# Edge sort of a fused four-layer GNN: one-hots laid out with the edge tile innermost and compared in bfloat16

## The chip, the cores and the metric

One core of one Trainium2 chip runs the whole program. The metric is the device time of one execution in microseconds (us); lower is better. Given here are the median of three executions and, beside it, one further execution taken under the hardware profiler, from which all rows come.

## The reference, cut to what matters

Four graph layers run one after the other on 3125 nodes with 128 features and 50000 edges; the edges are sorted by destination, not by source.

```python
edge_index = jnp.stack([src, dst])
deg = jnp.maximum(jax.ops.segment_sum(jnp.ones(dst.shape), dst, num_segments=3125), 1.0)
h = relu(layernorm(x)); x = x + L0_gnn(h, edge_attr_16, ..., edge_index)   # three GCN layers
h = relu(layernorm(x)); x = x + L1_gnn(h, edge_index, ...)                 # sum of |h[dst] - h[src]|, "sage"
h = relu(layernorm(x)); x = x + L2_gnn(h, edge_index, ...)                 # messages by an MLP, "mlp"
h = relu(layernorm(x)); x = x + L3_gnn(h, deg ** -0.5, rel_emb, ..., src, dst, edge_type_500)   # "rel"
```

Each layer gathers rows by `src`, and sums into rows by `dst`. The kernel does this with one-hot matrices on TensorE, so it first has to know which edge goes from which block of 128 nodes to which other one.

## The kernel before

Nodes lie in NB = 25 blocks of 128. For each destination block b a window of JT = 18 tiles of 128 edges is read (edge = tile j, partition p); a window holds all edges of its block and some of its neighbours'. `kw` holds six float32 fields for each edge of each window. Its field KEY is 32 times the destination block plus the source block. The fields SLO and DLO are the low seven bits of source and destination, plus one.

The **edge sort** puts the edges of each destination block into buckets by source block, one bucket being up to 128 slots. It is a loop over 25 blocks (`over_blocks`: block 0, a rolled loop of two blocks a turn, and the last two), double buffered by the parity of the block. For block b:

- VectorE, `buckets_of` (L901): `ohs[p, j, s]` is 1 where the key equals 32 b + s. It is a 128 x 450 comparison of `iota` with KEY, inputs float32, output bfloat16. It is issued one block ahead.
- TensorE, `prefix` (L1682, L1684): one matmul with a triangular matrix and 17 with a matrix of ones, over 450, 425, 400, ... 25 columns, which leave in PSUM how many edges of the same bucket come before each edge. Moving operand and PSUM output are contiguous runs.
- GpSimd, `make_values` (L637): two products of `ohs` with SLO and DLO, 128 x 450 each, into `vals`.
- VectorE, `sort_block`: product of `ohs` and the counts in PSUM (L916), a reduction over s that gives `rank` (L919), and the slot one-hot `ohr[p, j, k]`, 1 where rank equals k (L922, 128 x 2304, inputs float32, output bfloat16).
- TensorE, `slots` (L1694): 18 matmuls, one for each tile j, stationary `ohr[:, j, :]` (128 columns), moving `vals[:, j]` (50 columns).
- VectorE, `column` (L909): subtracts one from the 128 x 50 result in PSUM; GpSimd, `keep_column` (L646): copies it to `slotc`; TensorE, `turn_rows` (L1702): transposes it; ScalarE (L1352) evicts it.

The order on each engine is written out by hand, with counted semaphores between them. VectorE: L901 of block b+1, then L916, L919, L922 of block b, then L909 of block b-1. TensorE: prefix of b+1, slots of b, transpose of b-1. GpSimd: the two products of b, then the copy of b-1. TensorE's prefix of b+1 waits for `ohs` of b+1; L916 of b waits for prefix of b; slots of b waits for `ohr` and `vals` of b; L909 of b waits for slots of b.

Ahead of the loop VectorE makes constants (`iota` from an integer table at L776, then the chain to `starts`), and layer norm statistics of x (L884 on); then it has nothing to do until the windows have come by DMA and ScalarE has evicted the last of them into `kw` (L1346). Behind the loop VectorE counts the filled slots and makes a flag, SyncE stores the sorted rows, and the edge stage (L942, L957, L1724 and on) starts.

Of the kernel before, what the change touches and what calls it, by code (L numbers as in the profile page):

```python
# [8 lines left out]
BF16 = mybir.dt.bfloat16  # L9
F16 = mybir.dt.float16  # L10
F32R = mybir.dt.float32r
ALU = mybir.AluOpType
ACT = mybir.ActivationFunctionType
AX = mybir.AxisListType
# [9 lines left out]
NB = -(-N // 128)  # L24
# [7 lines left out]
JT = 18  # L32
# [4 lines left out]
FIELDS = 6  # L37
WG = 6
WGROUPS = -(-NB // WG)
KEY, SLO, DLO, DST, TKEY, TCODE = range(FIELDS)  # L40
KW = FIELDS * JT
# [22 lines left out]
def build(nc, x_in, src_in, dst_in, typ_in, srcrow_in, dstrow_in, dstgrp_in, ea_in, w_in, w1_in, rows_in, cols_in,  # L64
          rel_in, relblk_in, out):
    ctx = ExitStack()
    with ctx:
# [3 lines left out]
        def sem(name):  # L71
            return ctx.enter_context(nc.semaphore(name))

        def sems(name, n):
            return [sem(f"{name}{k}") for k in range(n)]
# [20 lines left out]
        iota = sb("iota", [128, NP])  # L96
# [5 lines left out]
        ident_b, lower_b, ones_b = (sb(n, [128, 128], BF16) for n in ("ident_b", "lower_b", "ones_b"))  # L102
        kw = sb("kw", [128, NB * KW])
# [10 lines left out]
        G0, Q0, W0, T0 = 0, 4800, 9600, 16000  # L114
# [8 lines left out]
        def cut(first, *shape, dt=F32, parts=128):  # L123
            n = 1
            for k in shape:
                n *= k
            words = n // 2 if dt == BF16 else n
            v = area[0:parts, first:first + words]
            if dt != F32:
                v = v.bitcast(dt)  # L130
            if len(shape) == 2:
                return v.rearrange("p (a b) -> p a b", a=shape[0])
            if len(shape) == 3:
                return v.rearrange("p (a b c) -> p a b c", a=shape[0], b=shape[1])
            return v
# [20 lines left out]
        der_t = [cut(T0 + CW * 4 + 768 * k, FIELDS, 128) for k in range(len(TCH))]  # L156
        idx_i = cut(W0 + 3968, 3, TILES, dt=I32)

        ohs = [cut(225 * k, JT, NB, dt=BF16) for k in range(2)]
        vals = [cut(450 + 450 * k, JT, 2, NB, dt=BF16) for k in range(2)]  # L160
        ohr = [cut(1350 + 1152 * k, JT, 128, dt=BF16) for k in range(2)]
        m32 = cut(3654, JT, NB)
        rank = cut(4104, JT)
        filled = cut(4200, NB, NB)
        stage = [cut(4830 + 25 * k, 2 * NB, dt=BF16) for k in range(2)]
        slotr = cut(T0 + CW * 6, NB, 128, dt=BF16, parts=2 * NB)
# [29 lines left out]
        ps = ctx.enter_context(nc.psum_tensor("ps", [128, 4096], F32))  # L196
# [3 lines left out]
        chain_s, mm_s, flat_out, flag_made, passed = (sem(n) for n in (  # L200
            "chain_s", "mm_s", "flat_out", "flag_made", "passed"))
        norm_s, root_x, side_made, win_in = sem("norm_s"), sem("root_x"), sem("side_made"), sems("win_in", WGROUPS)
        kw_t, kw_c, der_s, der_c = sem("kw_t"), sem("kw_c"), sem("der_s"), sem("der_c")
        store, stored, full = sem("store"), sem("stored"), sem("full")
        pe_n, act_n, dve_n, pool_n = sem("pe_n"), sem("act_n"), sem("dve_n"), sem("pool_n")
# [2 lines left out]
        s_ohs, s_pre, s_mul, s_rank, s_ohr, s_val, s_slot, s_col, s_row, s_rowc, rows_out, s_keep = (sem(n) for n in (  # L208
            "s_ohs", "s_pre", "s_mul", "s_rank", "s_ohr", "s_val", "s_slot", "s_col", "s_row", "s_rowc", "rows_out", "s_keep"))
# [406 lines left out]
        def _(pool):  # L616
# [16 lines left out]
            def make_values(b, par, nth, last):  # L633
                pool.wait_ge(s_ohs, after(b))
                pool.wait_ge(s_slot, after(b, back=2))
                for k, f in ((0, SLO), (1, DLO)):
                    ins = pool.tensor_tensor(vals[par][:, :, k, :], ohs[par],  # L637
                                             kw[:, bass.ds(b * KW + f * JT, JT)].unsqueeze(2).to_broadcast([128, JT, NB]),
                                             ALU.mult)
                ins.then_inc(s_val, 1)  # L640
                if not is_first(b):
                    keep_column(b - 1, 1 - par)
# [107 lines left out]
        def _(dve):  # L750
# [39 lines left out]
            link(dve.tensor_scalar(small[:, 2, :], small[:, 1, :], float(EP - WE), None, ALU.min))  # L790
            link(dve.tensor_copy(starts[:, :], small[0:1, 2, :]))
            assert links[0] == START_CHAIN

            def step(ph, name, ins):
                tick("dve", ph, name, ins)
# [87 lines left out]
            for b in range(NB):  # L883
                last = dve.bn_stats(stats_x[:, b, :], x[:, b, :])  # L884
# [12 lines left out]
            def buckets_of(b, par):  # L897
                dve.wait_ge(s_val, after(b, back=2))
                dve.wait_ge(s_mul, after(b, back=2))
                dve.wait_ge(s_pre, after(b, back=2))  # L900
                dve.tensor_tensor(ohs[par], iota[:, bass.ds(b * 32, NB)].unsqueeze(1).to_broadcast([128, JT, NB]),  # L901
                                  kw[:, bass.ds(b * KW + KEY * JT, JT)].unsqueeze(2).to_broadcast([128, JT, NB]),
                                  ALU.is_equal).then_inc(s_ohs, 1)

            def column(b, par):
# [6 lines left out]
            def sort_block(b, par, nth, last):  # L912
                if not last:
                    buckets_of(b + 1, 1 - par)
                dve.wait_ge(s_pre, after(b))
                dve.tensor_tensor(m32, ohs[par], ps[:, 512 * par:512 * par + JT * NB].rearrange("p (j s) -> p j s", s=NB),  # L916
                                  ALU.mult).then_inc(s_mul, 1)
                dve.wait_ge(s_mul, after(b))
                dve.tensor_reduce(rank, m32, AX.X, ALU.add).then_inc(s_rank, 1)  # L919
                dve.wait_ge(s_rank, after(b))  # L920
                dve.wait_ge(s_slot, after(b, back=2))
                dve.tensor_tensor(ohr[par], iota[:, 0:128].unsqueeze(1).to_broadcast([128, JT, 128]),  # L922
                                  rank.unsqueeze(2).to_broadcast([128, JT, 128]), ALU.is_equal).then_inc(s_ohr, 1)
                if not is_first(b):
                    column(b - 1, 1 - par)

            dve.wait_ge(kw_c, 2 * WGROUPS)
            buckets_of(0, 0)
            over_blocks(dve, sort_block)
            column(NB - 1, 0)  # L930
# [694 lines left out]
        def _(pe):  # L1625
# [51 lines left out]
            def prefix(b, par):  # L1677
                at_ps = 512 * par
                pe.wait_ge(s_ohs, after(b))
                pe.wait_ge(s_mul, after(b, back=2))  # L1680
                flat_ones = ohs[par].rearrange("p j s -> p (j s)")
                pe.matmul(ps[:, at_ps:at_ps + JT * NB], lower_b[:, :], flat_ones, start=True, stop=False, skip_group_check=True)  # L1682
                for d in range(1, JT):
                    last = pe.matmul(ps[:, at_ps + d * NB:at_ps + JT * NB], ones_b[:, :], flat_ones[:, 0:(JT - d) * NB],  # L1684
                                     start=False, stop=(d == JT - 1), skip_group_check=True)
                last.then_inc(s_pre, 1)

            def slots(b, par):
                at_ps = 1024 + 512 * par
                pe.wait_ge(s_ohr, after(b))  # L1690
                pe.wait_ge(s_val, after(b))
                pe.wait_ge(s_col, after(b, back=2))
                for j in range(JT):
                    last = pe.matmul(ps[:, at_ps:at_ps + 2 * NB], ohr[par][:, j, :],  # L1694
                                     vals[par][:, j, :, :].rearrange("p a s -> p (a s)"), start=(j == 0), stop=(j == JT - 1))
                last.then_inc(s_slot, 1)

            def turn_rows(b, par):
# [423 lines left out]
```

## Time and profile before

| | us |
|---|---|
| median of 3 executions | 2435.55 |
| lowest and highest | 2435.29, 2437.02 |
| the profiled execution, device time | 2430.07 |
| its span, first to last instruction | 2428.3 |
| sort loop in it, from the first L901 to the first L942 | 61.84 to 195.72 |
| TensorE busy, share of the span | 1991.9, 82% |
| VectorE busy | 1548.1, 64% |
| ScalarE busy | 874.8, 36% |
| GpSimd busy | 423.2, 17% |

In the profile, PE is TensorE's matmuls, PEld its weight loads, DVE is VectorE, ACT ScalarE, POOL GpSimd, SPq SyncE's DMA queue; "area" is one large tile in which most named tiles lie. Busy time is that of instructions, and waits inside of an instruction count as busy. PEclk is the clock granted to TensorE as a share of 2.4 GHz. A row of the windows view gives the stretch and its length, then the busy us (and instructions) of PE, PEld, DVE, ACT and POOL, then PEclk, the DMA engines' share and GB/s. The sort loop is 5.5% of the span, and its busiest engine isn't the busiest of the whole.

### The profile page before, as it was taken

To read this page: it belongs to the slowest core of one execution; us is meant where nothing else is said; L and a number is where in the kernel's file an instruction comes from. 1 tells how busy PE (TensorE), PEld (TensorE's weight loads), DVE (VectorE), ACT (ScalarE), POOL (GpSimd) and SP (SyncE) were. 2 spreads that over 40 slices of the span, in tenths; PEclk is the share of its full clock that TensorE was granted. 3 is DMA by queue.
4 is the path that set the end of the run, shared out by engine and by line. 5 is a ranking of instruction groups with operands and counts; after the bars stand their busy time and mean duration, and the time that the engine had idled before them with its cause. 6 is when DMAs were issued, how large, how long until landed. Compare 5 with 4: busy or idle time off the path is not lost. (4 is left out here: it accounts for less than half of the span.)

```text
span 2428.3 us, 46543 instructions
## 1 busy us (share of the span) xinstructions
PE 1991.9 (82%) x16909; PEld 1382.5 (57%) x16988; DVE 1548.1 (64%) x3313; ACT 874.8 (36%) x1466; POOL 423.2 (17%) x326
## 2 busy tenths in 40 slices
PE   1768999999929999995988888857999986466797
PEld 1444555555515555664777777656898873233354
DVE  3996766676742434365777777556888865699701
ACT  2004555555520211234666666453323224211000
POOL 0441111111101211122555555410000000000000
PEclk6888999999969999997999999978999997699999
DMA  4001111111147655542333333113444420100063
GB/s 132 3 0 40 65 59 59 58 58 58 65 63 221 201 182 186 180 128 58 97 97 97 96 97 95 52 33 102 131 130 128 127 91 16 67 0 0 14 187 112
DMA packets 157799, 217.43 MB, mean 90 GB/s; under 512 B 14499, under 2 KB 110478, under 8 KB 157234
## 3 DMA queue, kind: packets, MB, share of 16 engines
q1 hardware_dynamic: 157619, 214.97, 29.1%
q8 instruction: 120, 1.97, 0.3%
q14 instruction: 60, 0.49, 0.1%
HBM read 179.49 MB, written 35.44 MB: 89 GB/s over the span
## 5 line engine op out<-in xcount | busy, mean ns | idle before, releaser
L1888 PE MATMUL ps<-area 128*128 128x128 bf16 x7500 | 475.8, 220 | 17.4 <-DVE area L1107 17.3
L1888 PEld LDWEIGHTS ps<-area 128*128 128x128 bf16 x7500 | 426.7, 98 | 60.0 <-issue 51.7
L1816 PE MATMUL ps<-area 128*128 128x128 bf16 (+1 forms) x2934 | 409.0, 299 | 58.6 <-DMA area<-a_d 48.3
L1484 ACT ACTIVATE msg<-ps 128x512 fp32r<-128x512 f32 x471 | 277.8, 596 | 289.0 <-PE ps L1888 275.8
L1816 PEld LDWEIGHTS ps<-area 128*128 128x128 bf16 x3000 | 232.6, 98 | 232.3 <-issue 59.1
L1917 PE MATMUL ps<-msg,ohseg 128*128 128x512 f32 (+1 forms) x1250 | 294.9, 357 | 69.3 <-POOL msg L715 44.1
L1118 DVE SCALAR_TENSOR_TENSOR msg<-ps,msg 128x512 fp32r<-128x512 f32 x314 | 214.9, 684 | 181.2 <-ACT msg L1484 181.1
L1735 PE MATMUL ps<-area 128*128 128x385 f32 x900 | 326.7, 503 | 0.0
L715 POOL TENSOR_TENSOR msg<-area,msg 128x512 fp32r<-128x512 f32 (+1 forms) x157 | 228.6, 1456 | 228.9 <-ACT area L1490 227.4
L957 DVE TENSOR_TENSOR area<-iota_b,slotc 128x640 bf16<-128x640 bf16 x250 | 190.6, 819 | 116.3 <-PE ps L1744 116.2
L1735 PEld LDWEIGHTS ps<-area 128*128 128x128 f32 x900 | 161.4, 190 | 156.4 <-issue 63.7
L1917 PEld LDWEIGHTS ps<-msg,ohseg 128*128 128x128 f32 x1250 | 189.6, 189 | 99.8 <-issue 59.4
L1129 DVE TENSOR_TENSOR ohseg<-iota,slotc 128x512 fp32r<-128x512 f32 (+3 forms) x350 | 216.2, 626 | 0.0
L1250 DVE TENSOR_SCALAR area<-iota_h,kw 128x512 bf16<-128x512 f16 (+1 forms) x900 | 191.5, 289 | 0.4 <-PE ps L2038 0.4
L1364 ACT ACTIVATE area<-ps 128x1536 f32<-128x1536 f32 (+1 forms) x125 | 165.5, 1324 | 27.4 <-PE ps L1724 23.0
L1107 DVE TENSOR_SCALAR area<-area,iota_p 128x1024 bf16<-128x1024 bf16 x314 | 163.5, 521 | 5.5 <-DMA area<-rows_mlp 4.0
L1371 ACT ACTIVATE area<-ps 128x640 bf16<-128x640 f32 x125 | 87.9, 703 | 193.5 <-PE ps L1744 193.5
L2038 PE MATMUL ps<-area 128*128 128x512 bf16 x437 | 108.5, 384 | 44.4 <-DVE area L1250 43.7
L654 POOL COPY deg<-area 128x1 f32 (+1 forms) x25 | 50.7, 2027 | 441.7 <-ACT area L1377 441.7
L1724 PE MATMUL ps<-w,area 17*128 17x384 f32 x900 | 117.1, 540 | 4.2 <-issue 2.7
L2038 PEld LDWEIGHTS ps<-area 128*128 128x128 bf16 x450 | 40.3, 99 | 105.0 <-DVE area L1250 61.7
L1645 PE MATMUL ps<-wts,area 128*128 128x128 f32 x350 | 63.3, 352 | 42.7 <-DVE lns_n L823 11.9
(182 smaller groups left out, 1876.6 us busy)
## 6 DMA issues: line engine op xcount, KB each, us to landing
area<-a_d SPq DMA_DIRECT2D x100, 800.0 KB, 4.5
area<-rows_sage SPq DMA_DIRECT2D x156, 256.0 KB, 3.3
area<-rows_mlp SPq DMA_DIRECT2D x156, 256.0 KB, 3.3
a_d<-area SPq DMA_DIRECT2D x25, 800.0 KB, 3.5
e_d<-area SPq DMA_DIRECT2D x25, 192.0 KB, 3.4
tab_a<-area SPq DMA_DIRECT2D x15, 320.0 KB, 2.4
acc<-e_d SPq DMA_DIRECT2D x15, 320.0 KB, 4.9
area<-ea_in SPq DMA_DIRECT2D x50, 42.5 KB
```

The costliest lines, as they stand in the source:

```text
L715: pool.tensor_tensor(msg[u % 3][:, 0:n, 3, :], far_off[u % 2][:, 0:n, :], msg[u % 3][:, 0:n, 2, :].bitcast(F32), ALU.subtract).then_inc(b_ ...
L957: ins = dve.tensor_tensor(oha[f][:, a, :, :].rearrange("p b k -> p b k"), iota_b[:, :].unsqueeze(1).to_broadcast([128, CB, 128]), slotc[:, ...
L1107: dve.tensor_scalar(ohT_flat[u % 3][:, 0:256 * n], rb[u % ROWBUFS][:, 0:256 * n], iota_p[:, 0:1], None, ALU.is_equal).then_inc(b_oht[p], 1)
L1118: dve.scalar_tensor_tensor(out=msg[u % 3][:, 0:n, 1, :], in0=z_bank(u, n).rearrange("p (q f) -> p q f", f=D), scalar=0.0, in1=msg[u % 3][: ...
L1129: ins = dve.tensor_tensor(ohseg[u % 3][:, j:j + n, :], iota[:, 0:128].unsqueeze(1).to_broadcast([128, n, 128]), at_slots.to_broadcast([128 ...
L1250: ins = dve.tensor_scalar(dst[:, j, :], iota_h[:, 0:width], kw[:, bass.ds(b * KW + (field * JT + g * TT + j), 1)], None, ALU.is_equal)
L1364: act.activation(zr[f][:, 0:n, 0:384], zps[:, 0:n, :], ACT.Relu).then_inc(e_relu, 1)
L1484: act.activation(msg[u % 3][:, 0:n, k, :], z_bank(u, n).rearrange("p (q f) -> p q f", f=D), func)\
L1735: last = pe.matmul(ps[:, 2048:2433], oh[par][:, j, :], zr[f][:, r, :], start=(g == 0 and r == 0), stop=(g == GROUPS - 1 and r == 1))
L1816: last = pe.matmul(ps[:, at_ps + k:at_ps + k + width], parts[:, q * CB + s, part, :], ring[r][:, s, k:k + width], start=(q == 0 and s == 0 ...
L1888: last = pe.matmul(z_bank(u)[:, 128 * j:128 * j + 128], ohT[u % 3][:, j, side_of, :], parts(b, s)[:, part, :], start=(opens and part == 0 ...
L1917: last = pe.matmul(sum_bank(b, 128 * n), ohseg[u % 3][:, j, :], msg[u % 3][:, j, 0:n, :].rearrange("p a f -> p (a f)"), start=(s == 0), st ...
```

## The change

The one-hots of the sort are stored with the tile j innermost: `ohs[p, s, j]`, `vals[p, a, s, j]`, `ohr[p, k, j]`, and `m32[p, s, j]`. `rank` becomes bfloat16. Two tables are new, both bfloat16: `iota_jt[p, k, j]` holds k for every j (2304 elements, made once ahead of the layer norm statistics), and `keys_b[p, b, j]` holds KEY minus 32 b (450 elements, made once when `kw` is complete). A semaphore `keyed` guards both. The comparison L901 then reads `iota_jt` and a row of `keys_b` that is repeated over s; L922 reads `iota_jt` and `rank` repeated over k; in both the innermost 18 elements are adjacent in inputs and output, where before one input of each was a single element repeated. The reduction reads `m32` with a step of 25 rows' place, that is 18 float32. On TensorE the 17 accumulating prefix matmuls read and write 25 runs of 18-d elements in place of one run, and slots reads its weights `ohr[:, :, j]` and its moving operand with a step of 18 bfloat16 elements (36 bytes).

```diff
-        ohs = [cut(225 * k, JT, NB, dt=BF16) for k in range(2)]
-        vals = [cut(450 + 450 * k, JT, 2, NB, dt=BF16) for k in range(2)]
-        ohr = [cut(1350 + 1152 * k, JT, 128, dt=BF16) for k in range(2)]
-        m32 = cut(3654, JT, NB)
-        rank = cut(4104, JT)
+        ohs = [cut(225 * k, NB, JT, dt=BF16) for k in range(2)]
+        vals = [cut(450 + 450 * k, 2, NB, JT, dt=BF16) for k in range(2)]
+        ohr = [cut(1350 + 1152 * k, 128, JT, dt=BF16) for k in range(2)]
+        m32 = cut(3654, NB, JT)
+        rank = cut(4104, JT, dt=BF16)
+        keys_b = cut(4880, NB, JT, dt=BF16)
+        iota_jt = cut(W0 + 1088, 128, JT, dt=BF16)
...
-                    ins = pool.tensor_tensor(vals[par][:, :, k, :], ohs[par],
-                                             kw[:, bass.ds(b * KW + f * JT, JT)].unsqueeze(2).to_broadcast([128, JT, NB]),
+                    ins = pool.tensor_tensor(vals[par][:, k, :, :], ohs[par],
+                                             kw[:, bass.ds(b * KW + f * JT, JT)].unsqueeze(1).to_broadcast([128, NB, JT]),
                                              ALU.mult)
...
+            dve.tensor_copy(iota_jt, iota[:, 0:128].unsqueeze(2).to_broadcast([128, 128, JT])).then_inc(keyed, 1)
...
-                dve.tensor_tensor(ohs[par], iota[:, bass.ds(b * 32, NB)].unsqueeze(1).to_broadcast([128, JT, NB]),
-                                  kw[:, bass.ds(b * KW + KEY * JT, JT)].unsqueeze(2).to_broadcast([128, JT, NB]),
+                dve.tensor_tensor(ohs[par], iota_jt[:, 0:NB, :], keys_b[:, bass.ds(b, 1), :].to_broadcast([128, NB, JT]),
                                   ALU.is_equal).then_inc(s_ohs, 1)
...
-                dve.tensor_tensor(m32, ohs[par], ps[:, 512 * par:512 * par + JT * NB].rearrange("p (j s) -> p j s", s=NB),
+                dve.tensor_tensor(m32, ohs[par], ps[:, 512 * par:512 * par + JT * NB].rearrange("p (s j) -> p s j", j=JT),
                                   ALU.mult).then_inc(s_mul, 1)
                 dve.wait_ge(s_mul, after(b))
-                dve.tensor_reduce(rank, m32, AX.X, ALU.add).then_inc(s_rank, 1)
+                with nc.allow_low_precision(reason="one term of each sum is not zero, and ranks over 256 match nothing"):
+                    dve.tensor_reduce(rank, m32.rearrange("p s j -> p j s"), AX.X, ALU.add).then_inc(s_rank, 1)
...
-                dve.tensor_tensor(ohr[par], iota[:, 0:128].unsqueeze(1).to_broadcast([128, JT, 128]),
-                                  rank.unsqueeze(2).to_broadcast([128, JT, 128]), ALU.is_equal).then_inc(s_ohr, 1)
+                dve.tensor_tensor(ohr[par], iota_jt, rank.unsqueeze(1).to_broadcast([128, 128, JT]),
+                                  ALU.is_equal).then_inc(s_ohr, 1)
...
             dve.wait_ge(kw_c, 2 * WGROUPS)
+            block_key = iota[:, 0:32 * NB].rearrange("p (b k) -> p b k", k=32)[:, :, 0:1]
+            dve.tensor_tensor(keys_b, kw[:, :].rearrange("p (b f j) -> p b f j", f=FIELDS, j=JT)[:, :, KEY, :],
+                              block_key.to_broadcast([128, NB, JT]), ALU.subtract).then_inc(keyed, 1)
+            dve.wait_ge(keyed, 2)
...
-                flat_ones = ohs[par].rearrange("p j s -> p (j s)")
-                pe.matmul(ps[:, at_ps:at_ps + JT * NB], lower_b[:, :], flat_ones, start=True, stop=False, skip_group_check=True)
+                ranks = ps[:, at_ps:at_ps + JT * NB].rearrange("p (s j) -> p s j", j=JT)
+                pe.matmul(ranks, lower_b[:, :], ohs[par], start=True, stop=False, skip_group_check=True)
                 for d in range(1, JT):
-                    last = pe.matmul(ps[:, at_ps + d * NB:at_ps + JT * NB], ones_b[:, :], flat_ones[:, 0:(JT - d) * NB],
+                    last = pe.matmul(ranks[:, :, d:JT], ones_b[:, :], ohs[par][:, :, 0:JT - d],
                                      start=False, stop=(d == JT - 1), skip_group_check=True)
...
-                    last = pe.matmul(ps[:, at_ps:at_ps + 2 * NB], ohr[par][:, j, :],
-                                     vals[par][:, j, :, :].rearrange("p a s -> p (a s)"), start=(j == 0), stop=(j == JT - 1))
+                    last = pe.matmul(ps[:, at_ps:at_ps + 2 * NB].rearrange("p (a s) -> p a s", a=2), ohr[par][:, :, j],
+                                     vals[par][:, :, :, j], start=(j == 0), stop=(j == JT - 1))
```

## Rows read from the trace of the kernel before

**Rows 1.** Windows view: the sort, and the edge stage's begin.
```profile
62.00:190.00 128.00, 88.16 (x917) 60.78 (x918) 121.55 (x124) 6.24 (x23) 56.04 (x74) 0.81 0.00 2
196.00:640.00 444.00, 431.78 (x2275) 228.18 (x2275) 304.49 (x274) 246.07 (x271) 47.92 (x22) 0.99 0.16 59
```
**Rows 2.** Timeline, one block of the loop: start us, us, engine, line, operation.
```profile
144.78 0.20 DVE L909 TENSOR_SCALAR area<-ps 128x50 bf16<-128x50 f32 x1
144.90 0.61 DVE L901 TENSOR_TENSOR area<-iota,kw 128x450 bf16 x1
144.99 0.63 PE L1694 MATMUL ps<-area 128*128 128x50 bf16 x18 [2.35 <-DVE area L909]
145.14 0.45 POOL L646 COPY slotc<-area 128x50 bf16 x1 [2.70 <-DVE area L909]
145.55 1.83 POOL L637 TENSOR_TENSOR area<-area,kw 128x450 bf16<-128x450 bf16 x2
146.08 0.62 DVE L919 TENSOR_REDUCE area<-area 128x18 f32<-128x450 f32 x1
146.73 3.07 DVE L922 TENSOR_TENSOR area<-iota,area 128x2304 bf16<-128x2304 f32 x1
```
**Rows 3.** The same timeline: L922 without GpSimd beside it, third, and last.
```profile
72.05 2.56 DVE L922 TENSOR_TENSOR area<-iota,area 128x2304 bf16<-128x2304 f32 x1
76.49 3.08 DVE L922 TENSOR_TENSOR area<-iota,area 128x2304 bf16<-128x2304 f32 x1
186.18 3.28 DVE L922 TENSOR_TENSOR area<-iota,area 128x2304 bf16<-128x2304 f32 x1
```
**Rows 4.** The same timeline: a prefix at full clock, and at half.
```profile
139.82 0.63 PE L1694 MATMUL ps<-area 128*128 128x50 bf16 x18 [0.68 <-DVE area L922]
140.64 0.36 PE L1682 MATMUL ps<-area,lower_b 128*128 128x450 bf16 x1
140.83 1.80 PE L1684 MATMUL ps<-area,ones_b 128*128 128x425 bf16 x17
62.56 0.54 PE L1682 MATMUL ps<-area,lower_b 128*128 128x450 bf16 x1 [1.18 <-ACT kw L1346]
62.89 3.40 PE L1684 MATMUL ps<-area,ones_b 128*128 128x425 bf16 x17
```
**Rows 5.** Groups by line on VectorE: us in all, mean ns | idle before.
```profile
L916 DVE TENSOR_TENSOR area<-area,ps 128x450 f32<-128x450 bf16 x25 | 15.2, 610 | 3.3 <-PE ps L1684 3.3
L957 DVE TENSOR_TENSOR area<-iota_b,slotc 128x640 bf16<-128x640 bf16 x250 | 190.6, 819 | 116.3 <-PE ps L1744 116.2
L777 DVE TENSOR_SCALAR area<-area 125x25 int32<-125x25 int32 x1 | 0.2, 184 | 0.0
L790 DVE TENSOR_SCALAR small<-small 128x25 f32<-128x25 f32 x1 | 0.2, 179 | 0.0
```
**Rows 6.** One line's instructions on GpSimd: duration ns min/median/max.
```profile
L637 POOL TENSOR_TENSOR area<-area,kw x50: 934/938/1189, 62.6 to 186.1; 128x450 bf16<-128x450 bf16 x50
```
**Rows 7.** Groups by line of TensorE's weight loads, bfloat16 and float32.
```profile
L1694 PEld LDWEIGHTS ps<-area 128*128 128x128 bf16 x450 | 14.2, 100 | 41.6 <-DVE area L909 22.5 <-DVE area L922 19.1
L1735 PEld LDWEIGHTS ps<-area 128*128 128x128 f32 x900 | 161.4, 190 | 156.4 <-issue 63.7 <-ACT area L1377 6.0
```
**Rows 8.** Groups on VectorE that stand for the two new tables.
```profile
L776 DVE CAST iota<-area 128x3200 f32<-128x3200 int32 x1 | 1.8, 1827 | 0.0
L1262 DVE TENSOR_TENSOR kw<-kw,iota 128x450 f32<-128x450 f32 x1 | 0.6, 629 | 0.7 <-DVEq L356 0.7
```
**Rows 9.** Timeline ahead of the loop and at its begin.
```profile
27.98 9.72 ACT L1337 ACTIVATE side<-x,area 128x128 f32<-128x128 f32 x25 [1.33 <-DVE area L895]
37.61 0.74 ACT L1346 ACTIVATE kw<-ps 128x432 f32<-128x432 f32 x2
45.42 0.77 ACT L1346 ACTIVATE kw<-ps 128x432 f32<-128x432 f32 x2 [7.07 <-PE ps L1674]
61.84 1.16 DVE L901 TENSOR_TENSOR area<-iota,kw 128x450 bf16<-128x450 f32 x2 [33.89 <-ACT kw L1346]
```

More of the change, by code:

```diff
@@ L202, in build @@
         norm_s, root_x, side_made, win_in = sem("norm_s"), sem("root_x"), sem("side_made"), sems("win_in", WGROUPS)
+        keyed = sem("keyed")
         kw_t, kw_c, der_s, der_c = sem("kw_t"), sem("kw_c"), sem("der_s"), sem("der_c")
```

## The prediction

> **What bounds the kernel now.** I read the windows view first, to find the engine of this stage. Over the whole span PE is the busiest engine, but in the sort (62 to 190 us) DVE is busy 121.55 of 128.00 us, PE 88.16 and POOL 56.04 [rows 1]. Only this stage is touched, and the edge stage behind it starts when its flag is made, so what the loop loses or gains goes to the end one for one. The stages behind run the same instructions.
>
> Next, the timeline of one block [rows 2]. DVE's five instructions stand end to start: L909 at 144.78, L901 at 144.90, L916 at about 145.43, L919 at 146.08, L922 at 146.73. From the third L922 (76.49) to the last (186.18) [rows 3] there are 22 blocks, 109.69 / 22 = 4.99 us each; over all 24 intervals, from 67.64, the mean is 118.54 / 24 = 4.94 us.
>
> One thing is hidden in DVE's busy time. L922 takes 2.56 us when POOL is idle and 3.07 to 3.08 us in the steady loop [rows 3]. In the block shown, L922 starts at 146.73, POOL's two products run from 145.55 to 147.38 and L922 ends at 149.80, 2.42 us behind them [rows 2]; 2304 elements at 1 per 0.96 GHz cycle are 2.40 us. So L922 begins to stream only when POOL has ended: it waits about 0.5 us inside of its own record. L916 and L919 lie beside the same products and keep the 0.61 and 0.62 us of 450 elements [rows 2, 5]. The real cycle of a block is therefore: L909, L901, POOL's copy behind it (0.45 us, 0.23 alone, so held by L901 in the same way), the two products (1.83 us), the streaming of L922, the next L909. With 0.12 + 0.61 + 0.04 + 1.83 + 2.42 less 0.08 of overlap it gives 4.94 us, the step from 144.78 to 149.72.
>
> PE is not in this cycle. At full clock slots and prefix take from 139.82 to 142.63, 2.81 us with the transpose between [rows 4]; at half clock (block 0) prefix alone is 3.73 us from 62.56 to 66.29, against 1.99 at full clock. The granted clock in the stage is 0.81 [rows 1].
>
> **The change part by part.**
>
> *L922.* Its inputs become bfloat16 and its innermost 18 elements adjacent. The trace has no all-bfloat16 two-input instruction of this shape. The bounds: one element per cycle, as L957, which is all bfloat16 with one input repeated innermost and takes 819 ns for 640 elements, 1 per cycle and 0.15 us [rows 5]; and half of the streaming, 1.20 us in place of 2.40. I take two per cycle: what differs from L957 is just the repeated innermost element, and the change puts the repetition on the outer dimension. Gain 1.20 us a block; alone it would be 1.36 us long.
> The Trainium skill ("Vector Engine (DVE) Microarchitecture Reference", section 5.1) says that a two-source instruction with 16-bit operands takes two elements a cycle if each has a step of one innermost, that a row read again and again keeps this, and that one element read again runs at one per cycle. By this rule L957 is slow for the reason named and the new L922 takes 1.36 us; L957's 819 ns agrees, and no row shows the fast half.
>
> *L901.* The same step for 450 elements: 0.61 us falls by 0.23 to 0.38 us. It stands ahead of POOL's copy and products, so the 0.23 us is on the cycle. Its bound is no gain.
>
> *L916 and L919.* L916 reads PSUM and float32 and stays at 0.61 us. L919 now reads with a step of 72 bytes. L777 reads 25 words at a step of 64 bytes in 184 ns, L790 25 adjacent ones in 179 [rows 5]: 0. The upper bound is its streaming twice, 0.47 us more; L922 waits about 0.5 us for POOL where this would lie, so this too is hidden, and costs 0.47 us a block only if that cover is gone.
>
> *POOL's products.* Same count, 25 rows of 18 in place of 18 of 25, and a float32 row in place of a repeated element. I take the median 938 ns [rows 6]. Bounds: none saved, and the longest of them, 1189 ns, which is 0.50 us a block.
>
> *Prefix on PE.* The columns are the same, in 25 short runs. Below: 0. I take 5%, 0.1 us, for odd run lengths. Above, as if each column cost two: the half-clock row, 3.73 us for 1.99 [rows 4].
> The Trainium skill ("Advanced Engine Details and Errata", PSUM Cachelines) states that any non-contiguous access slows matmuls significantly, and that every two consecutive elements should be adjacent for best throughput; here all runs but those of a single element have such pairs. The first half speaks against this change and is a rival below. No row of this trace has a strided matmul.
>
> *Slots on PE.* Weights and moving operand come with a step of 36 bytes. A pair of load and matmul now takes 0.63 / 18 = 35 ns [rows 4]; a load's record is 100 ns, most of it overlapped [rows 7]. Bounds: 0, and every load at the full 190 ns of a float32 one, 155 ns more a pair, 2.8 us a block. Between these I take a doubled load pace, 26 ns more a pair, 0.47 us, the bfloat16 row being the nearest. PE's sequence is then 2.81 + 0.47 + 0.10 = 3.38 us at full clock.
>
> *The two tables.* `iota_jt` lies between 1.36 us (two per cycle, as the cast L776, 3200 elements in 1827 ns [rows 8]) and the 2.56 us of 2304 elements at one per cycle [rows 3]. It moves the statistics and ScalarE's 9.72 us of L1337 back, and so the first L1346, from 37.61 to 40.2 us at most; the next was due at 45.42 [rows 9], so it is hidden. DVE itself idles 33.89 us ahead of 61.84. Without this cover it would cost 1.4 to 2.6 us once. `keys_b` waits for the last window and delays all: L1262, 629 ns [rows 8], and the wait behind it, 0.1: +0.73 us. Bounds 0.5 and 1.0.
>
> **The sum.** Steady block: 4.99 - 1.20 - 0.23 = 3.56 us, set by POOL's products and L922; PE's 3.38 us fit under it. 22 blocks: 109.7 becomes 78.3, gain 31.4. The first two intervals are 118.54 - 109.69 = 8.85 us now. They have no wait for POOL but PE starts at half clock (prefix of block 0 is 3.7 us); I take 4.0 us each, gain 0.8. Behind the last L922: it ends 1.2 us earlier, slots costs 0.47 more, gain 0.7. Ahead: -0.73, and 0.2 for the first prefix. In all 31.4 + 0.8 + 0.7 - 0.93 = 32.0 us. The profiled execution would fall from 2430.07 to 2398.1 us. The median stands 5.5 us above it, with the same work, so I subtract from the median: 2403.5 us.
>
> **The clock.** PE now idles up to 2.35 us a block between prefix and slots and its clock falls and rises within the stage (0.81). With PE busy over 90% of a shorter block I expect the level of the edge stage, 0.99 at 97% busy [rows 1]. At half clock all through, PE's sequence would be near 5 us (1.7 for prefix, some 0.3 for slots more), and little would be gained.
>
> **The rivals.**
> - *PE becomes the bound, still faster.* Loads or moving reads with a step cost four times the pace (116 ns a pair for 35): 2.81 + 1.46 + 0.1 = 4.37 us a block, 24 x (4.94 - 4.37) = 14 us gained: 2422 us. For: nothing shows a strided operand on PE, and slack is only 0.18 us. Against: float32 loads with twice the bytes exist at 190 ns fully exposed.
> - *The non-contiguous runs halve PE's pace in prefix* (the rule above): 1.99 becomes 3.73, PE 2.81 + 1.74 + 0.47 = 5.02 us against 4.94: with the head +3 us, 2438 us; with the weights' pace kept it would be 4.55, 2427 us.
> - *Slower: strided weights in slots.* At the float32 load's 190 ns PE's sequence is 2.81 + 2.8 + 0.1 = 5.7 us and the block follows: 24 x 0.76 = 18, with the head 19 us lost, 2455 us. It decides from 4.94 us, that is 2.1 us more, or 118 ns more a pair. For: nothing else in the trace reads a stationary operand with a step. Against: the load's pace now is far under its record.
> - *The modes don't engage:* L922 stays at one per cycle. Only the tables remain, +1 us: 2436 us, no change.
> - *POOL's wait shrinks too* (products shorter, or L922 gets in ahead): DVE's own work is 4.99 - 0.5 - 1.43 = 3.0 us, so PE bounds at 3.38: 24 x 1.56 = 37 us gained, 2398 us; with PE at 3.0, 2390 us.
>
> **How the numbers follow.** Forecast (2398 to 2412, with POOL's or the reduction's upper bound in it) 0.45; PE bound but faster (2412 to 2430) 0.22; gain above the forecast (2390 to 2398) 0.08; no change, by the modes or by the half-pace runs near 2436, 0.08; slower (2440 to 2470), by strided weights or runs, 0.17. So faster 0.75, same 0.08, slower 0.17; 0.2% is 4.9 us, about what a measurement of this kernel tells from none. The range must leave out no more than 0.2: 2392 to 2437. The forecast's own range is 2398 to 2412.
>
> **What would show it.** L922 at 1.36 us in its first, POOL-free instance and near 1.9 us in the steady ones, still ending 1.2 us behind POOL; L901 near 0.38; steps of 3.5 to 3.6 us between L922s; 18 slot matmuls in about 1.1 us, no DVE idle ahead of L916; granted clock above 0.95 in the loop; the first L942 at about 163.7 us in place of 195.72. Wrong if DVE waits for PE at L916 or L909 (the PE rivals), if the short L922 doesn't appear (the modes), or if a difference shows behind the loop.

## The result, and the profile after

| | before | after |
|---|---|---|
| median | 2435.42 us (4 runs) | 2411.61 us (4 runs) |
| lowest to highest | 2435.15 to 2437.02 | 2406.73 to 2414.10 |
| profiled execution, span | 2430.07, 2428.3 us | 2412.12, 2410.3 us |

The ratio is 0.9905, 95% interval 0.9892 to 0.9917: 23.8 us less. The forecast was 2403.5 us, within 2392 to 2437, and faster. The gain fell short by 8 us of the 32 forecast; the time lies at the far end of the forecast's own 2398 to 2412.

The loop is where the time went. Line numbers shift from kernel to kernel: the comparison that makes the slot one-hot (2304 elements) is L922 before and L926 after, and L923, L927, L929 or L930 in some runs below. Slots are always the PE row of 18 matmuls, prefix the rows with `lower_b` and `ones_b`, and GpSimd's products the POOL row of 128x450. The timeline of the kernel after, one block, to set beside [rows 2]; the last line is the last such comparison:

```profile
81.05 0.20 DVE L912 TENSOR_SCALAR area<-ps 128x50 bf16<-128x50 f32 x1
81.17 0.39 DVE L905 TENSOR_TENSOR area<-area 128x450 bf16<-128x450 bf16 x1
81.42 0.23 POOL L649 COPY slotc<-area 128x50 bf16 x1 [1.55 <-DVE area L912]
81.71 2.02 POOL L640 TENSOR_TENSOR area<-area,kw 128x450 bf16<-128x450 bf16 x2
...
81.81 1.89 PE L1702 MATMUL ps<-area 128*128 128x50 bf16 x18
82.03 0.62 DVE L919 TENSOR_TENSOR area<-area,ps 128x450 f32<-128x450 bf16 x1 [0.48 <-PE ps L1692]
82.69 1.00 DVE L923 TENSOR_REDUCE area<-area 128x18 bf16<-128x450 f32 x1
...
83.64 0.24 PE L1710 MATMUL ps<-ident_b,area 128*50 128x128 bf16 x1
83.73 1.36 DVE L926 TENSOR_TENSOR area<-area 128x2304 bf16<-128x2304 bf16 x1
...
83.81 0.36 PE L1690 MATMUL ps<-area,lower_b 128*128 128x450 bf16 x1
...
84.01 2.03 PE L1692 MATMUL ps<-area,ones_b 128*128 128x425 bf16 x17
...
164.64 1.36 DVE L926 TENSOR_TENSOR area<-area 128x2304 bf16<-128x2304 bf16 x1
```

The comparison of 2304 elements takes 1.36 us for 3.07, and now each block has a stretch in which VectorE waits: 0.48 us ahead of L919, released by PE's prefix (L1692). PE's instructions stand end to start: slots at 81.81, transpose at 83.64, prefix at 83.81 until 86.04. The next slots start at 85.86, 0.18 us ahead of that end. The step is 4.05 us. The bound has moved from VectorE and GpSimd to TensorE; slots take 1.89 us for 18 pairs, where before they took 0.63 [rows 4]. The waits view of the kernel after (us in total, times, longest) over 66 to 166 us has it in a row that before had only the first block's wait in it:

```profile
DVE area L919 <- PE ps L1692: 15.9, 24, 3.6
```

The windows view, to set beside [rows 1], says that PE is nearly always busy, and at the full clock:

```profile
62.00:150.00 88.00, 85.87 (x767) 68.97 (x768) 72.25 (x107) 5.16 (x19) 46.11 (x61) 0.98 0.01 2
```

PE is busy 85.87 of 88.00 us, at a granted clock of 0.98 (full speed, 2.4 GHz, nearly all the time) where it was 0.81. Groups of the kernel after; the second number behind the bar is the mean duration in ns:

```profile
L640 POOL TENSOR_TENSOR area<-area,kw 128x450 bf16<-128x450 bf16 x50 | 49.8, 1018 | 61.2 <-issue 60.4
L923 DVE TENSOR_REDUCE area<-area 128x18 bf16<-128x450 f32 x25 | 24.9, 998 | 0.9
L905 DVE TENSOR_TENSOR area<-area 128x450 bf16<-128x450 bf16 x25 | 9.5, 385 | 0.0
```

And ahead of the loop and behind it:

```profile
20.33 1.36 DVE L796 CAST area<-iota 128x2304 bf16<-128x2304 f32 x1
61.90 0.63 DVE L933 TENSOR_TENSOR area<-kw,iota 128x450 bf16<-128x450 f32 x1 [31.81 <-ACT kw L1354]
173.24 2.56 DVE L950 TENSOR_TENSOR area<-iota,kw 128x2304 f32<-128x2304 f32 x1 [1.98 <-issue]
```

The edge stage starts at 173.24 in place of 195.72: 22.5 us earlier. The two profiled spans differ by only 18.0. The other 4.5 us are lost far behind the loop, 2.8 of them in one stretch of dense chunks between the third layer's messages and the fourth layer. In the windows view of after it is

```profile
1984.20:2084.70 100.50, 50.00 (x173) 33.49 (x173) 52.92 (x201) 45.08 (x94) 0.00 (x0) 0.64 0.06 17
```

and before it took 97.70 us, with the same 173 matmuls busy 47.86 us, VectorE busy 52.96 us and the same mean clock of 0.64. The work is the same and only TensorE's share of it longer, so I take it for the phase in which the two clock levels meet the chunks; that isn't shown. Single executions differ by as much: the profiled execution of before was 5.4 us faster than its own median. The medians differ by 23.8 us, the loop by 22.5.

### The profile page after: what moved, and what is told of

It reads as the page before. It is cut to its first block and busy times, and to the rows that moved or that the text cites. A ratio compares the mean times of both kernels' runs of the same rounds, so it can differ in the third digit from the quotient of the medians.

```text
span 2410.3 us, 46602 instructions
## 1 busy us (share of the span) xinstructions
PE 2017.0 (84%) x16988; PEld 1410.3 (59%) x16988; DVE 1513.6 (63%) x3315; ACT 875.0 (36%) x1466; POOL 422.0 (18%) x326
## 3 DMA queue, kind: packets, MB, share of 16 engines
q8 instruction: 121, 1.98, 0.3%
## 5 line engine op out<-in xcount | busy, mean ns | idle before, releaser
L1824 PE MATMUL ps<-area 128*128 128x512 bf16 (+1 forms) x3000 | 415.2, 301 | 54.8 <-DMA area<-a_d 48.3
```

The source lines that it names most:

```text
L1824: last = pe.matmul(ps[:, at_ps + k:at_ps + k + width], parts[:, q * CB + s, part, :], ring[r][:, s, k:k + width], start=(q == 0 and s == 0 ...
```

## The experiments

Two theories of the slow slots were to be told apart: that the step of the weights makes them slow (W, the one thing that the prediction had priced), or that of the moving operand (M). Beside them stood the question what bounds once TensorE is relieved. The step from one L926 to the next (L922 before) is the mean of 22 of the 24 intervals of each trace, without the first two, which are different. It is 4.99 us in before and 4.05 in after. It holds the last intervals too, which are up to 0.6 us shorter where GpSimd and VectorE bound. Ratios are to the executions of before that were timed with each run. "Slots" is the PE row of 18 matmuls at full clock.

### Only the slot one-hot, or only the rest

```diff
 # e1: the kernel before, and of the change only
+        ohr = [cut(1350 + 1152 * k, 128, JT, dt=BF16) for k in range(2)]
+        rank = cut(4104, JT, dt=BF16)
+                dve.tensor_tensor(ohr[par], iota_jt, rank.unsqueeze(1).to_broadcast([128, 128, JT]), ALU.is_equal)
+                    last = pe.matmul(..., ohr[par][:, :, j], vals[par][:, j, :, :].rearrange("p a s -> p (a s)"), ...)
 # e2: the kernel after, and of before
+        ohr = [cut(1350 + 1152 * k, JT, 128, dt=BF16) for k in range(2)]
+                dve.tensor_tensor(ohr[par], iota[:, 0:128].unsqueeze(1)..., rank.unsqueeze(2)..., ALU.is_equal)
+                    last = pe.matmul(..., ohr[par][:, j, :], vals[par][:, :, :, j], ...)
```

> The kernel before with the slot one-hot alone changed: ohr with the tile innermost, iota_jt and rank in bfloat16; ohs, vals, m32 and prefix as before. So slots' weights have a step of 36 bytes and its moving operand is contiguous. Theory W (the step of the weights makes slots slow, 1.90 us in place of 0.63): slots stays at 1.85 to 1.9 us, TensorE needs 2.81 + 1.25 = 4.05 us a block, VectorE's and GpSimd's cycle is 4.99 - 1.20 = 3.79 us, so the block is 4.05 us and the median near 2412 us. Theory M (the step of the moving operand does it): slots falls to 0.6 to 0.7 us, VectorE and GpSimd bound at 3.79 us, near 2407 us. The reduction, with a bfloat16 output but adjacent input: 0.62 us if the step of its input made it 1.00 us, 1.00 us if the output's type did.

> The changed kernel with the slot one-hot put back: ohr, its float32 comparison and a float32 rank as before; ohs, vals, m32 and prefix stay as changed. Slots' weights are contiguous, its moving operand has the step. The comparison of 2304 elements keeps VectorE the bound: 4.99 - 0.23 = 4.76 us a block, and up to 0.38 us more if the reduction is no longer hidden by the wait for GpSimd; median 2430 to 2437 us. Theory W: slots at 0.63 to 0.8 us. Theory M: slots at 1.9 us. The reduction: 1.00 us if the step of its input made it slow, 0.62 us if the bfloat16 output did. Prefix 2.38 us from first to last as in the changed kernel.

Measured for the slot one-hot alone: 2402.27 us, ratio 0.9865 (0.9845 to 0.9885), 3.785 us a block. One block of its timeline:

```profile
121.49 0.20 DVE L912 TENSOR_SCALAR area<-ps 128x50 bf16<-128x50 f32 x1
121.61 0.61 DVE L904 TENSOR_TENSOR area<-iota,kw 128x450 bf16 x1
...
121.62 1.30 PE L1699 MATMUL ps<-area 128*128 128x50 bf16 x18 [0.27 <-DVE area L926]
...
122.39 1.84 POOL L639 TENSOR_TENSOR area<-area,kw 128x450 bf16<-128x450 bf16 x2
122.78 0.62 DVE L923 TENSOR_REDUCE area<-area 128x18 bf16<-128x450 f32 x1
...
123.53 1.92 DVE L926 TENSOR_TENSOR area<-area 128x2304 bf16<-128x2304 bf16 x1
```

Slots are at 1.30 us: neither theory's number. Strided weights alone cost 0.67 us, where weights and moving operand together cost 1.27: not all and not nothing. VectorE has no wait for PE any more; L926's record is 1.92 us again, 0.56 of it the wait for GpSimd, and the block is the predicted 4.99 - 1.20 = 3.79. The median came 5 us under the 2407 that went with this block.

Measured for the rest alone: 2436.85 us, ratio 1.0011 (1.0001 to 1.0020), 5.09 us a block, so no gain, rather a loss of 0.1%, and 0.1 us a block longer in the trace, where 4.76 was expected. Rows of one block:

```profile
122.76 0.20 DVE L912 TENSOR_SCALAR area<-ps 128x50 bf16<-128x50 f32 x1
...
123.47 1.83 PE L1702 MATMUL ps<-area 128*128 128x50 bf16 x18
123.67 1.98 POOL L640 TENSOR_TENSOR area<-area,kw 128x450 bf16<-128x450 bf16 x2 [0.32 <-issue]
...
124.34 0.99 DVE L923 TENSOR_REDUCE area<-area 128x18 f32<-128x450 f32 x1
...
125.45 2.61 DVE L926 TENSOR_TENSOR area<-iota,area 128x2304 bf16<-128x2304 f32 x1
```

L926 ends 2.41 us behind GpSimd's products, as in the kernel before. The products take 1.98 to 2.00 us in place of 1.83, and start 0.65 and 0.91 us behind L912 in turn, in place of 0.77 and 0.91: 0.16 us more and 0.06 less, which is the 0.10 us. Of the 0.23 us that L905 is shorter, only 0.06 reach the cycle.

With contiguous weights and a moving operand at 36 bytes slots are 1.83 us. Of the two theories, M has the larger part. The reduction with a float32 output but a strided input is 0.99 us, with a bfloat16 output and an adjacent input (the row of the kernel above) 0.62: it is the step, not the type. The change is thus two changes. The slot one-hot gains 31 us by itself, the layout of everything else gains nothing by itself, and takes 7 to 10 us from the first when both are made (gains of 31.2 and 23.8 us, each against its own runs of before; ratios 0.9865 and 0.9905, whose intervals don't overlap).

### Operands of TensorE read flat, in the kernel after

```diff
 # e3: weights adjacent
-                    ... ohr[par][:, :, j], ...
+                    ... ohr[par].rearrange("p k j -> p (k j)")[:, 128 * j:128 * j + 128], ...
 # e5: the moving operand too
-                                     vals[par][:, :, :, j], ...
+                                     vals[par].rearrange("p a s j -> p (a s j)")[:, 2 * NB * j:2 * NB * j + 2 * NB], ...
 # e4: prefix alone, slots as in the kernel after
-                    last = pe.matmul(ranks[:, :, d:JT], ones_b[:, :], ohs[par][:, :, 0:JT - d],
+                    last = pe.matmul(ps[:, at_ps + d * NB:at_ps + JT * NB], ones_b[:, :], flat_ones[:, 0:(JT - d) * NB],
 # e3, e4, e5: the flag
-            link(dve.tensor_scalar(total[:, 1:2], ps[:, 3584:3585], float(E), None, ALU.not_equal))
+            link(dve.tensor_scalar(total[:, 1:2], ps[:, 3584:3585], 1e9, None, ALU.is_gt))
```

> The changed kernel, but slots reads each of its 18 weight tiles from 128 adjacent elements of ohr; what it multiplies is then another arrangement of the same tile, the sorted slots are wrong, and the flag that checks them is fixed at its usual value. The moving operand keeps its step. Theory W: slots falls to 0.63 to 0.8 us, TensorE to 2.9 us a block, and the block to what VectorE and GpSimd need, 3.56 us by the prediction's sum: median 2435.4 - 32 = 2403 us. Theory M: slots stays at 1.9 us, block 4.05 us, 2412 us.

Measured: slots 1.84 us, 3.98 us a block, median 2413.6 us (2407.1 to 2415.7), ratio 0.9916 (0.9896 to 0.9935). Theory M holds. Taking the weights' step away leaves nearly all: 1.30 us for strided weights alone and 1.84 for the moving operand alone make 1.90 together, so the two run beside each other and the slower one shows.

> The changed kernel, but prefix reads ohs and writes PSUM in one contiguous run for each matmul as before (the counts are then wrong, the flag is fixed at its usual value). Theory: the short runs cost 0.2 us of the 2.4 us that prefix takes; TensorE bounds, so the block falls from 4.05 to 3.85 us, 5 us less in all, near 2407 us. Rival (TensorE's sum is not the bound, a chain through VectorE is): prefix falls by 0.2 us and the block stays at 4.05 us.

Measured: 2408.13 us, ratio 0.9888 (0.9865 to 0.9911), 3.90 us a block. The 17 accumulating matmuls take 1.80 us in place of 2.03, so the runs cost 0.23 us. The block falls by 0.15 us of the 0.23, and no further:

```profile
120.37 0.20 DVE L912 TENSOR_SCALAR area<-ps 128x50 bf16<-128x50 f32 x1
...
120.73 0.23 POOL L649 COPY slotc<-area 128x50 bf16 x1 [1.50 <-DVE area L912]
...
121.02 2.00 POOL L640 TENSOR_TENSOR area<-area,kw 128x450 bf16<-128x450 bf16 x2
...
122.48 1.76 DVE L926 TENSOR_TENSOR area<-area 128x2304 bf16<-128x2304 bf16 x1
```

VectorE has stopped waiting for PE, and L926 is 1.76 us: it starts at 122.48, GpSimd ends at 123.02, and it ends 1.22 us behind that. The next floor is that of [rows 2] in shorter form.

> The changed kernel, but slots reads both its weights and its moving operand as adjacent elements (another arrangement of the same tiles, the sorted slots are wrong, the flag that checks them is fixed). Slots should take 0.63 us as before, TensorE 3.0 us a block. The question is what bounds then. The prediction's sum: 3.56 us a block, 12 us under the changed kernel's time in all (24 x 0.49), near 2400 us. Rival from the flat-prefix run: GpSimd's copy and its two products, 1.00 us each now, and the streaming of the slot one-hot behind them make 3.87 us a block, 4 us under the changed kernel, near 2407 us, with that instruction 1.8 us long in its record again.

Measured: slots 0.63 us, 2408.12 us, ratio 0.9889 (0.9872 to 0.9905), 3.88 us a block, L926 at 1.77 and 1.93 us. The rival holds: with TensorE wholly relieved the changed kernel stands at 3.88 us, not at the 3.56 of my sum. Of the 4.05 us, TensorE is answerable for 0.17 only (0.14 if the shorter last intervals are left out).

### The distance between elements, and a faster version

```diff
 # e7: the slot one-hot alone (e1), stored as 9 pairs of tiles; e8: JG = 6
+JG = 2
-        ohr = [cut(1350 + 1152 * k, 128, JT, dt=BF16) for k in range(2)]
+        ohr = [cut(1350 + 1152 * k, JT // JG * 128, JG, dt=BF16).rearrange("p (g k) j -> p g k j", k=128) for k in range(2)]
-                dve.tensor_tensor(ohr[par], iota_jt, rank.unsqueeze(1).to_broadcast([128, 128, JT]),
+                dve.tensor_tensor(ohr[par], iota_g.unsqueeze(1).to_broadcast([128, JT // JG, 128, JG]),
+                                  rank.rearrange("p (g j) -> p g j", j=JG).unsqueeze(2).to_broadcast([128, JT // JG, 128, JG]),
                                   ALU.is_equal).then_inc(s_ohr, 1)
-                    ... ohr[par][:, :, j], ...
+                    ... ohr[par][:, j // JG, :, j % JG], ...
 # e10: the kernel after, vals in pairs; e11: vals in sixes, and ohr in pairs as in e7
-        vals = [cut(450 + 450 * k, 2, NB, JT, dt=BF16) for k in range(2)]
+        vals = [cut(450 + 450 * k, JT // 2, 2 * NB, 2, dt=BF16) for k in range(2)]
```

> The ohr-only kernel with the slot one-hot stored as 9 pairs of tiles: the innermost run has 2 elements, so the weights of a tile have a step of 4 bytes in place of 36; everything else as in the ohr-only kernel. If the distance between weights sets the pace of the loads (18 pairs of load and matmul in 1.30 us at 36 bytes, 0.63 adjacent), slots falls to 0.6 to 0.8 us; if any step does it, slots stays at 1.30 us. The comparison itself should keep two elements per cycle, 1.36 us. The block is bound by GpSimd and VectorE at 3.79 us either way, the median near 2402 us.

Measured: 2400.06 us, ratio 0.9856 (0.9839 to 0.9872), 3.784 us a block; slots 0.63 to 0.64 us; the comparison 1.36 us in its first, undisturbed instance. A row of 2 elements innermost is enough for two per cycle, and weights 4 bytes apart load as fast as adjacent ones. Its interval and that of the change (0.9892 to 0.9917) don't overlap: this version beats both kernels, by some 11 us the changed one. From the slot one-hot alone (0.9845 to 0.9885) it can't be told apart, as expected, since there TensorE isn't the bound.

> The ohr-only kernel with ohr stored in 3 groups of 6 tiles: weights with a step of 12 bytes. At 4 bytes slots took 0.63 us, at 36 bytes 1.30 us. If the cost comes from leaving some nearby stretch, 12 bytes lies at or between the two; block 3.79 us in any case, since GpSimd and VectorE bound.

Measured: slots 1.03 us, 3.785 us a block, one timed run at 2405.8 us. 12 bytes lies between the two.

> The changed kernel with vals stored as 9 pairs of tiles, so that slots' moving operand has a step of 4 bytes in place of 36; weights keep 36. If the distance of the moving elements sets 1.84 us, slots falls to the weights' own 1.30 us, TensorE to 3.8 us, and the block to the GpSimd and VectorE floor of 3.9 us; if any step does it, slots stays at 1.9 us and the block at 4.05 us.

Measured: slots 1.30 us, the weights' share alone; 3.76 us a block, one timed run at 2401.9 us. GpSimd's products fell from 1018 to 954 ns in the mean with this layout, which I had not expected; that is 0.13 us a block for the two, and so it came under the 3.9 us of the floor.

> The changed kernel with ohr in pairs (weights' step 4 bytes, free by the pairs run) and vals in groups of 6, so that the moving operand has a step of 12 bytes. At 4 bytes it is hidden under the weights' 1.30 us, at 36 bytes it takes 1.84 us for 18 matmuls. Slots' duration is the moving operand's price at 12 bytes alone: 0.63 us if free, 1.84 us if as dear as 36. Block 3.76 to 3.88 us, bound by GpSimd.

Measured: slots 1.43 us, 4.09 us a block, one timed run at 2413.5 us. The block forecast was missed: GpSimd's two products took 2.19 us with runs of 6, against 1.87 in pairs and 2.00 in runs of 18.

The slots of these runs (18 pairs of load and matmul, us, at full clock), by the step of the stationary and of the moving operand:

| weights' step | moving step | slots |
|---|---|---|
| adjacent | adjacent | 0.63 |
| 4 bytes | adjacent | 0.63 |
| 4 bytes | 4 bytes | 0.64 |
| 12 bytes | adjacent | 1.03 |
| 36 bytes | adjacent | 1.30 |
| 4 bytes | 12 bytes | 1.43 |
| adjacent | 36 bytes | 1.84 |
| 36 bytes | 36 bytes | 1.90 |

Three of these rows from the timelines: the pairs run (4 bytes, adjacent),

```profile
122.91 0.64 PE L1701 MATMUL ps<-area 128*128 128x50 bf16 x18 [0.93 <-DVE area L927]
```

the sixes run (12 bytes, adjacent),

```profile
122.49 1.03 PE L1701 MATMUL ps<-area 128*128 128x50 bf16 x18 [0.53 <-DVE area L927]
```

and the run with vals in sixes (4 bytes, 12 bytes).

```profile
120.25 1.43 PE L1707 MATMUL ps<-area 128*128 128x50 bf16 x18 [0.16 <-DVE area L930]
```

The Trainium skill ("SBUF — State Buffer", the note on cachelines ahead of the engine doors) says that accesses keep full rate while at least two fall in the same line of 16 bytes, and that each access to a new line pays. The order of the table agrees: at 4 bytes, four elements to 16 bytes, the step is free; at 36 bytes, one to a line, it costs most; 12 bytes lies between. These runs don't tell this cause from another that grows with the distance.

### GpSimd's products and the copy

```diff
 # e9: the slot one-hot alone (e1), one product
-                for k, f in ((0, SLO), (1, DLO)):
+                for k, f in ((0, SLO),):
 # e12: the kernel after with ohr and vals in pairs, and on ScalarE instead of GpSimd
+                act.wait_ge(s_col, after(b))
+                act.activation(slotc[:, bass.ds(b, 1), :].rearrange("p a s -> p (a s)"), stage[par], ACT.Copy).then_inc(s_keep, 1)
```

> The ohr-only kernel with one of GpSimd's two products left out (the destination half of vals is filled with zeros once, some 1 to 2 us ahead of the loop; the sorted slots are wrong, the flag is fixed). Theory (the slot one-hot waits inside of its record until GpSimd's products have ended): its record falls from 1.9 to 1.36 us, the block from 3.79 us to 3.4 us, where TensorE's 3.40 us and VectorE's 3.3 us bound; 24 x 0.39 - 1.5 = 8 us less than the ohr-only kernel, near 2394 us. Rival (it waits for something else): block stays at 3.79 us, near 2403 us.

Measured: 2389.17 us, ratio 0.9810 (0.9793 to 0.9826), 3.27 us a block.

```profile
122.19 0.94 POOL L639 TENSOR_TENSOR area<-area,kw 128x450 bf16<-128x450 bf16 x1
122.58 0.62 DVE L926 TENSOR_REDUCE area<-area 128x18 bf16<-128x450 f32 x1
...
123.32 1.36 DVE L929 TENSOR_TENSOR area<-area 128x2304 bf16<-128x2304 bf16 x1
```

GpSimd ends at 123.13, ahead of L929's start, and L929 is 1.36 us in every instance. The wait inside of the record is gone, and 13 us with it, 5 more than expected, since the block went under my 3.4 us. This shows what the reading of [rows 2, 3] had inferred, here in the kernel with the short comparison: the comparison waits for GpSimd, and the block with it.

> The changed kernel with both one-hot operands of slots in pairs of tiles (steps of 4 bytes) and GpSimd's copy into slotc made by ScalarE, which has 0.27 us of work a block. Theory (GpSimd's work between the two comparisons, which exclude it, bounds the block): its products start about 0.1 us earlier, 3.65 us a block, some 3 us less in all than with the copy, near 2397 us. Rival (the start of the products is set by the end of the bucket one-hot, not by the copy): 3.76 us, 2400 us. Slots 0.63 us, prefix 2.38 us.

Measured: 2412.09 us, ratio 0.9897 (0.9880 to 0.9914), 4.00 us a block. Both sides missed. No run has these two layouts with the copy on GpSimd; the nearest, with vals in pairs alone, took 3.76 us a block. The timeline shows the difference:

```profile
121.86 0.20 DVE L909 TENSOR_SCALAR area<-ps 128x50 bf16<-128x50 f32 x1
...
122.06 0.64 PE L1702 MATMUL ps<-area 128*128 128x50 bf16 x18 [1.03 <-DVE area L909]
...
122.90 1.85 POOL L642 TENSOR_TENSOR area<-area,kw 128x450 bf16<-128x450 bf16 x2 [2.18 <-PE ps L1702]
```

Without the copy between them the products run one block further ahead, up to the double buffer of `vals`, and are released by slots of two blocks before, which had the same buffer. They start 0.99 and 1.05 us behind L909 in turn, in place of 0.65 and 0.91, which is 0.24 us in the mean and the whole distance from 3.76 to 4.00. GpSimd ends later, so the comparison (L923) streams later. The copy's wait had kept the products in step; a new wait took its place.

## Why the prediction was right or wrong, point by point

The time and the direction came true, the forecast's account of the new bound did not. It had VectorE and GpSimd bound the block at 3.56 us with PE's 3.38 under it. Its own sign against that, DVE waiting for PE at L916, appeared (L919 of the kernel after, 24 waits, 0.48 us in the block shown), so the kernel after is the first rival, PE bound but faster, at a time that fell just inside the forecast's 2398 to 2412. That it fell there is in part luck: TensorE's two terms were 0.93 us a block too small, and the rest was 0.33 us too small, but only the larger of the two sequences shows.

- **What bounded before** was right: VectorE and GpSimd in one cycle, GpSimd's part hidden in L922's record. The one-product run shows the hidden wait, in the kernel with the short comparison.
- **L922, two per cycle**: 1.36 us forecast, 1.36 measured (1.41 at most). Alone it gave what the sum said, 3.79 us a block.
- **L901, 0.23 us on the cycle**: the instruction fell to 0.385 us, the cycle by much less. In [rows 2] GpSimd's products start 0.77 us behind L909, and 0.91 in the other of the two blocks of a turn; in the run with both operands of slots adjacent (e5) 0.66 and 0.91. What starts them is GpSimd's copy, whose own start, 0.36 us behind L909, was hidden by the longer L901, and in every other block 0.32 us of GpSimd's own issue. Some 0.17 us a block of the gain wasn't there; the run with only the rest changed (e2) shows the same.
- **GpSimd's products** at an unchanged 938 ns: 1018, so 0.16 us a block, within the bounds that I gave and not in the sum. With the 0.17 above this is the whole distance from 3.56 to the floor of 3.88 us.
- **L919, strided, at no cost**: 998 ns for 622. The row that I leaned on, 25 words at 64 bytes, doesn't carry to a reduction of 450 at 72. The upper bound of 0.47 held, and the cover, GpSimd's wait, held as well.
- **Prefix, 0.1 us**: 0.23. The Trainium skill ("Advanced Engine Details and Errata", PSUM Cachelines) says that any non-contiguous access slows matmuls significantly; the 17 matmuls with runs of 1 to 17 columns took 2.03 us for 1.80, 13% more, so what was measured is milder. The rival that had priced such runs at 1.74 us fell. Whether reading or writing costs the 0.23 us these runs don't tell.
- **Slots, 0.47 us**: 1.27, the term that was most mis-sized. I priced the weights' step and gave the moving operand nothing of its own, though both bounds stood under one heading. The moving operand alone makes it 1.84 us. The 26 ns that stood for a load's pace are in no row; the rows have 35 ns for a pair, and the runs 72 ns for strided weights and 102 for a strided moving operand. (In the rival, 116 ns is 3.3 times the 35 ns of a pair, not four times.) With the measured terms TensorE's sequence would be 2.81 + 1.27 + 0.23 = 4.31 us and not 3.38. It is 4.05: from 81.81 to 86.04 are 4.23 us, and the next slots start 0.18 us ahead of the end, an overlap that the sum left out. TensorE bounds, which was my first rival in a milder size (4.37 us and 2422 us forecast). But this cost only 0.17 us a block, as the floor was already at 3.88.
- **The tables**: `iota_jt` 1.36 us, hidden: `keys_b` starts at 61.90 us, where the loop began at 61.84 before. `keys_b` is 0.63 us, and the first comparison comes 0.88 us later than before (67.64 and 68.52) where 0.93 was forecast; right.
- **The clock**: 0.98 in the loop where above 0.95 was forecast; PE's idle stretch of 2.35 us a block is gone. The clock is 0.97 in e5 too, where PE is busy 67.23 of 88 us and idles about 1 us a block, and 0.89 with only the rest changed (e2), where several prefixes took 3.3 us for 2.02. No run shows the whole loop at half clock.
- **The sum**: loop end forecast at 163.7 us, measured 173.24. Of the 9.5 us late, 22 steps times 0.49 us (4.05 - 3.56) are 10.7; the first two intervals took 7.1 us for the 8.0 forecast, and the tail gave the rest back. Per block: 0.16 products, 0.17 their start, 0.17 TensorE.
- **Behind the loop** no instruction changed; 4.5 us went the other way in this pair of profiles, and not in the medians. The cause of these 4.5 us stays open.

## What to carry to other kernels

Ask of a change of layout what each reader pays for it, one by one: here VectorE's producer gained 1.20 us a block, TensorE's readers lost 1.5, the reduction 0.38 and GpSimd 0.16, and the half of the change that only moved the layout of the rest gained nothing. Here the comparison of 2304 elements took 1.36 us with only two adjacent elements innermost too; stored in pairs, what slots reads has a step of 4 bytes, and slots took 0.63 us as with adjacent elements. And when an instruction's record gets longer in company, look for what it waits for inside: what is gained then is the part behind the wait, and an instruction ahead of it (L901 here) gains only as far as it moves the other engine's work.

## What the runs showed of the hardware that I had not expected

- The moving operand of a bfloat16 matmul with 50 columns at a step of 36 bytes takes 1.84 us / 18 = 102 ns, some 2 ns a column, and the 128 weights at that step 1.30 / 18 = 72 ns; adjacent, the pair takes 35 ns. Loads and matmuls overlap, so the slower of the two shows (1.90 us with both). At a step of 4 bytes neither costs anything.
- A VectorE reduction of 450 float32 with a step of 72 bytes takes 998 ns against 622, 0.84 ns an element more, while 25 words with a step of 64 bytes cost 5 ns in all [rows 5]. What tells the two apart is open.
- GpSimd's product of 450 elements takes 0.95 us in the mean with rows of 25 or in pairs, 1.02 with rows of 18 and 1.12 with groups of 6. Why is open.
